# The last Strassen superunit of a two-layer block as 16 plain products in another stage

### What does this kernel compute?

```python
x = x + L0_xattn(layernorm(x), ctx)   # q, k rms-normed per head; 32 heads, 8 kv heads
x = x + L0_ffn(layernorm(x))          # 64 experts of rank 8, top 16, softmax gate
x = x + L1_xattn(layernorm(x), ctx)   # own rms norm inside; 32 heads, each with its k and v
x = x + L1_ffn(layernorm(x))          # silu(a) * b, 4-bit weights
# used in the change, in L1_xattn:
h_v = (key_value_states @ w_v.T).reshape(b, lk, H, DH)
```

### What does the change do?

`SUS` is 9 instead of 10: the last superunit (values of layer 1 for the last 8 heads) is gone from the projection stage. The same values are computed by 16 plain products `fill(k)`, each of 4 terms of 3 matmuls, 192 matmuls in all. Eight stand among the expert products, eight around the input norm of layer 1. For them the context (`F0_X`, `F0_Y`) and the weights (`F0_W`, `F0_V`) are loaded and split again in 16 chunks; the results go through ScalarE and `v_out` to `v1_d`. In the projection stage the key normalisation is given two more slots between its steps and one more superunit, and the context sums and low parts of superunit 0 are spread over more steps. Buffers in SBUF are laid out anew.

```diff
-SUS = 10
+SUS = 9
-    F0_R, F0_A, F0_B, F0_Q, F0_N = 0, 1, 5, 9, 12
+    F0_R, F0_A, F0_X, F0_W, F0_Y, F0_B, F0_V, F0_Q, F0_N = 0, 1, 5, 9, 13, 17, 21, 25, 28
...
-            return t // 5 if 1 <= n <= 3 and t >= 0 and t % 5 == 0 and t // 5 < 16 else None
+            return t // 5 if 1 <= n <= 4 and t >= 0 and t % 5 == 0 and t // 5 < 16 else None
...
+            def fill_store(k):
+                slot, b = k % 4, k % NB
+                act.wait_ge(fill_out, k + 1)
+                dst = v1_d[H - 2 * GH + GH * (k // NB):H - GH + GH * (k // NB), :, b, :].rearrange("h p n -> p h n")
+                act.dma_start(dst, heads4(v_out[:, slot, :])).then_inc(fill_stored[slot], 16)
+
+            def fill_evac(k):
+                act.wait_ge(fill_mm, k + 1)
+                if k >= 4:
+                    act.wait_ge(fill_stored[k % 4], 16 * (k // 4))
+                act.activation(v_out[:, k % 4, :], bank[:, 4 + k % 2, :], ACT.Copy).then_inc(fill_out, 1)
+                if k >= 1:
+                    fill_store(k - 1)
...
-                i = k0_turn(n, slot, 4)
+                i = k0_turn(n, slot, 6)
                 if i is not None:
                     dve.wait_ge(k_rstd, i + 1)
                     k_own = heads4(k_raw[:, i, :])
...
                     if n == 0 and s == 2:
+                        context_low(4)
+                    if n == 0 and s == 3:
                         context_sum((), 2, x[:, 4:6, :], x[:, 6:8, :], x[:, 4:6, :], ALU.subtract)
                         context_sum((1,), 2, stg[:, 4:6, :], x[:, 2:4, :], stg[:, 2:4, :], ALU.subtract)
-                        context_low(4)
+                    if n == 0 and s == 4:
                         context_low(5)
                         context_low(6)
+                    if n == 0 and s == 6:
                         dve.wait_ge(small_loaded, 16 * 7)
...
+            def fill(k):
+
+                c, b = k // NB, k % NB
+                if b == 0:
+                    wait_low(pe, f0_c, 0, (F0_W, F0_V)[c] + 3)
+                if k == 4:
+                    wait_low(pe, f0_c, 0, F0_Y + 3)
+                if k >= 2:
+                    pe.wait_ge(fill_out, k - 1)
+                if k in (8, 9):
+                    pe.wait_ge(zt_low, NB)
+                w = [(w_v[:, 0, kt, :], w_v[:, 1, kt, :]) if c == 0 else (wq_slot(0, 0, kt), wq_slot(0, 1, kt)) for kt in range(KT)]
+                product(pe, bank[:, 4 + k % 2, :], list(zip(wctx_tile(b), w))).then_inc(fill_mm, 1)
+
             router(0)
             experts(0)
             experts(1)
             ln_transpose(pe, 1, 4)
             ln_transpose(pe, 1, 5)
+            pe.wait_ge(ln_done, tiles_of(1, 4))
+            fill(0)
             experts(2)
             ln_transpose(pe, 1, 6)
             experts(3)
             ln_transpose(pe, 1, 7)
-            experts(4)
+            fill(1)
             router(1)
+            fill(2)
...
-            for b in range(5, NB):
+            for b in range(4, NB):
                 experts(b)
+            for k in range(3, NB):
+                fill(k)
...
-            for b in range(4):
-                ln_transpose(pe, 2, b, xw2)
+            fill(8)
+            ln_transpose(pe, 2, 0, xw2)
+            fill(9)
+            ln_transpose(pe, 2, 1, xw2)
+            fill(10)
+            ln_transpose(pe, 2, 2, xw2)
+            ln_transpose(pe, 2, 3, xw2)
+            fill(11)
             pe.wait_ge(ln_done, tiles_of(2, 4))
-
-            wait_low(pe, *q_weight(0, 0))
-            product(pe, bank[:, 0, :], [((w_q1[:, 0, 0, kt * P:(kt + 1) * P], w_q1[:, 0, 1, kt * P:(kt + 1) * P]), t)
-                                        for kt, t in enumerate(xn_half(0))]).then_inc(q1_mm, 1)
-            for b in range(4, NB):
-                ln_transpose(pe, 2, b, xw2)
+            queries(0, 0, 0)
+            fill(12)
+            ln_transpose(pe, 2, 4, xw2)
+            ln_transpose(pe, 2, 5, xw2)
+            fill(13)
+            ln_transpose(pe, 2, 6, xw2)
+            ln_transpose(pe, 2, 7, xw2)
+            fill(14)
             pe.wait_ge(ln_done, tiles_of(2, NB))
             queries(0, 0, 1)
             scores(0, 0, 0)
             queries(0, 1, 0)
             scores(0, 0, 1)
+            fill(15)
             queries(0, 1, 1)
```

More of the change, by code:

```diff
@@ L86, in two_layer_block @@
     v1_d = nc.dram_tensor("v1_d", (H, P, NB, P), F32).ap()
-    SU = [(l0_k, 0, "tok"), (l0_v, 0, "tok")] + [(l1_k, 2 * i, "head") for i in range(4)] + [(l1_v, 2 * i, "tok") for i in range(4)]
+    SU = [(l0_k, 0, "tok"), (l0_v, 0, "tok")] + [(l1_k, 2 * i, "head") for i in range(4)] + [(l1_v, 2 * i, "tok") for i in range(3)]
     SU_BANKS = (1, 3, 6, 7)
@@ L153, in two_layer_block @@
         kr = at("kr", [P, 2, TOK], R + 56 * KB)
[L154 to L157, removed]
+        w_o0 = at("w_o0", [P, 2, GH, D], R + 72 * KB, F32R)
+        sm0 = at("sm0", [P, GH, P], R + 64 * KB)
+        p0 = at("p0", [P, GH, P], R + 66 * KB)
+        p_t0 = at("p_t0", [P, 2, D], R + 68 * KB, F32R)
         o_t0 = at("o_t0", [P, 2, 2, D], R + 88 * KB, F32R)
@@ L194, in two_layer_block @@
-        sh = at("sh", [P, 3, D], R + 108 * KB, I32)
-        dq = at("dq", [P, 3, D], R + 114 * KB)
+        w_v = at("w_v", [P, 2, KT, D], R + 112 * KB, F32R)
+        v_out = at("v_out", [P, 4, D], 56 * KB)
+        o_t1 = at("o_t1", [P, 2, 2, 2, TOK], R + 24 * KB, F32R)
+        p_t1 = at("p_t1", [P, 2, D], R + 60 * KB)
+        q_t1 = at("q_t1", [P, 2, TOK], R + 64 * KB)
+        sm1 = at("sm1", [P, 2, 4, P], R + 72 * KB)
+        p1 = at("p1", [P, 2, 4, P], R + 76 * KB)
+        w_o1 = at("w_o1", [P, 2, 2, 2, D], R + 80 * KB, F32R)
@@ new lines, in two_layer_block @@
+        m1 = at("m1", [P, NB, P], R + 98 * KB)
+        v1 = at("v1", [P, 2, NB, P], R + 102 * KB)
+        w_q1 = at("w_q1", [P, 2, 2, D], R + 112 * KB, F32R)
+        k_t1 = at("k_t1", [P, 2, TOK], R + 120 * KB)
+        pk = at("pk", [P, 3, D], R, I32)
+        ps = at("ps", [P, 3, D], R + 6 * KB)
+        sh = at("sh", [P, 3, D], R + 12 * KB, I32)
+        dq = at("dq", [P, 3, D], R + 18 * KB)
+        h_t = at("h_t", [P, 2, 2, TOK], R + 24 * KB, F32R)
+        w_d = at("w_d", [P, 2, 2, D], R + 40 * KB, F32R)
@@ L196, in two_layer_block @@
+        sl = at("sl", [P, 2, HALF], R + 48 * KB)
+        hf = at("hf", [P, 2, HALF], R + 52 * KB)
+        w_u = at("w_u", [P, 2, 2, D], R + 112 * KB, F32R)
+        w_g = at("w_g", [P, 2, 2, D], R + 120 * KB, F32R)
         bank = top.enter_context(nc.psum_tensor("bank", [P, 8, 512], F32))
@@ L232, in two_layer_block @@
                 "s_max", "p_exp", "p_inv", "p_norm", "pt_mm", "pt_out", "pt_low", "v_high", "v_staged", "pv_mm", "ot_high", "ot_low", "o_mm", "x_added"))
[L233 removed]
+        (r_mm, r_out, sc_mm, sc_out, topk, sub_done, exp_done, gate_step, z_mm, z_out, z_gated, zt_mm, zt_high, zt_low, f0_mm, f0_added) = (
             sem("f0_" + n) for n in (
[L235 removed]
+                "r_mm", "r_out", "sc_mm", "sc_out", "topk", "sub", "exp", "gate_step", "z_mm", "z_out", "z_gated", "zt_mm", "zt_high", "zt_low", "mm", "added"))
         (q1_mm, q1_out, s1_mm, s1_biased, s1_masked, s1_max, s1_floor, p1_exp, p1_guard, p1_inv, p1_norm, pt1_mm, pt1_out,
@@ L240, in two_layer_block @@
                 "pt_mm", "pt_out", "pv_mm", "ot_high", "ot_low", "o_mm", "x_ready"))
+        fill_mm, fill_out = sem("fill_mm"), sem("fill_out")
+        fill_stored = [sem(f"fill_stored{i}") for i in range(4)]
         bias_loaded, k1_loaded, v1_loaded = ([sem(f"{n}_loaded{i}") for i in range(2)] for n in ("bias", "k1", "v1"))
@@ L448, in f0_dst @@
                 return w_r[:, part, :]
+            if i < F0_X:
+                return wq_slot(0, part, i - F0_A)
+            if F0_X <= i < F0_W:
+                return wctx[:, part, i - F0_X, 0:HALF]
+            if i < F0_Y:
+                return w_v[:, part, i - F0_W, :]
             if i < F0_B:
-                return wq_slot(0, part, i - F0_A)
+                return wctx[:, part, i - F0_Y, HALF:TOK]
+            if i < F0_V:
+                return wq_slot(1, part, i - F0_B)
             if i < F0_Q:
-                return wq_slot(1, part, i - F0_B)
+                return wq_slot(0, part, i - F0_V)
             return w_q1[:, (i - F0_Q) % 2, part, :]
@@ L457, in f0_src @@
                 return f0_r
+            if i < F0_X:
+                return f0_a[0, i - F0_A]
+            if i < F0_W:
+                return ctx_t[0, i - F0_X]
+            if i < F0_Y:
+                return l1_v[KVH - 2, i - F0_W]
             if i < F0_B:
-                return f0_a[0, i - F0_A]
+                return ctx_t[1, i - F0_Y]
+            if i < F0_V:
+                return f0_b[0, i - F0_B]
             if i < F0_Q:
-                return f0_b[0, i - F0_B]
+                return l1_v[KVH - 1, i - F0_V]
             return l1_q[i - F0_Q]
@@ L466, in f0_free, with wctx_tile @@
                 eng.wait_ge(q_mm, 56)
+            if i == F0_X + 2:
```

(77 more changed lines are left out.)

66 lines of the change are left out of this document (25 added, 41 removed).

### What did one profiled run look like?

How to read it: one execution, slowest core, us unless ns; L and a number is a source line. 1 busy time by engine, 2 the same in 40 slices (tenths; PEclk the granted TensorE clock), 3 DMA queues, 4 the chain that set the end, 5 groups by cost and what they waited for, 6 DMA issues and landing times.

```text
span 1747.2 us, 26898 instructions
## 1 busy us (share of the span) xinstructions
PE 1680.1 (96%) x8496; PEld 1405.5 (80%) x8496; DVE 1254.3 (72%) x2256; ACT 729.4 (42%) x1867; POOL 579.8 (33%) x436
## 2 busy tenths in 40 slices
PE   6999999998999999999998878999999999989998
PEld 5777888887788888888887767888888888868887
DVE  8787766765877777787888566666666666777775
ACT  4233322242544444454544336545445454542221
POOL 2454444434544545545543211111111111122221
PEclk9999999999999999999999989999999999989999
DMA  4364555543311111111101102322333323313231
GB/s 148 119 184 158 180 196 181 166 145 103 109 61 33 53 60 42 42 60 43 47 24 66 53 1 90 114 99 90 110 113 113 106 88 106 130 57 98 100 108 49
DMA packets 120679, 167.87 MB, mean 96 GB/s; under 512 B 9248, under 2 KB 62752, under 8 KB 120608
## 3 DMA queue, kind: packets, MB, share of 16 engines
q1 hardware_dynamic: 119712, 166.76, 29.5%
q10 hardware_dynamic: 896, 0.21, 0.1%
HBM read 122.89 MB, written 44.04 MB: 96 GB/s over the span
## 4 chain that ended last, share of the span: by engine, by line
PE 85%; DVE 9%; issue 3%; POOL 1%; ACT 1%; DMA 1%; SPq 0%; DVEq 0%; ACTq 0%; POOLq 0%
PE bank L298 24%; PE bank L300 23%; PE bank L299 23%; PE bank L326 5%; PE bank L1863 3%; PE bank L1654 3%; PE bank L1820 3%; DVE w_o L290 1%; DVE raw L1155 1%; DVE k_raw L1244 1%; POOL wop L402 1%; DMA raw<-l_k_dram 1%; DVE cb L1126 0%; DVE q_t L1197 0%; DVE x L1294 0%
## 5 line engine op out<-in xcount | busy, mean ns | idle before, releaser
L402 POOL TENSOR_TENSOR wop<-raw,wop 128x1024 fp32r<-128x1024 f32 x67 | 161.5, 2416 | 213.6 <-ACT wop L789 213.6
L298 PE MATMUL bank<-w_o,o_t 128*128 128x512 f32 x512 | 212.6, 415 | 1.4 <-DVE x L1294 1.4
L300 PE MATMUL bank<-w_o,o_t 128*128 128x512 f32 x512 | 201.3, 393 | 0.0
L299 PE MATMUL bank<-w_o,o_t 128*128 128x512 f32 x512 | 199.8, 390 | 0.0
L290 POOL TENSOR_TENSOR w_q<-raw,w_q 128x512 fp32r<-128x512 f32 x32 | 42.2, 1319 | 401.0 <-ACT w_q L286 401.0
L298 PE MATMUL bank<-wop,cb 128*128 128x512 f32 x336 | 134.8, 401 | 15.4 <-DVE p1t L1165 7.9
L789 ACT ACTIVATE wop<-raw 128x1024 fp32r<-128x1024 f32 x69 | 72.0, 1058 | 167.7 <-PE bank L300 162.1
L1521 DVE TENSOR_TENSOR x<-bank,x 128x512 f32<-128x512 f32 x128 | 88.1, 691 | 65.5 <-PE bank L300 64.5
L299 PE MATMUL bank<-wop,cb 128*128 128x512 f32 x336 | 132.9, 396 | 0.0
L300 PE MATMUL bank<-wop,cb 128*128 128x512 f32 x336 | 132.8, 395 | 0.0
L701 POOL TENSOR_TENSOR q_sq<-q_raw 128x512 f32<-128x512 f32 x64 | 71.2, 1113 | 164.1 <-ACT q_raw L802 164.1
(11 more groups left out here) (202 smaller groups left out, 4435.0 us busy)
## 6 DMA issues: line engine op xcount, KB each, us to landing
v_d<-stg SPq DMA_DIRECT2D x80, 256.0 KB, 2.6
k_d<-stg SPq DMA_DIRECT2D x64, 256.0 KB, 2.2
raw<-l_q_dram SPq DMA_DIRECT2D x64, 256.0 KB, 3.0
raw<-l_o_dram SPq DMA_DIRECT2D x64, 256.0 KB, 3.8
k_t<-k_d SPq DMA_DIRECT2D x32, 512.0 KB, 5.0
v<-v_d SPq DMA_DIRECT2D x32, 512.0 KB, 3.3
raw<-l_v_dram SPq DMA_DIRECT2D x20, 512.0 KB, 4.0
raw<-l_k_dram SPq DMA_DIRECT2D x19, 512.0 KB, 4.4
```

The costliest lines, as they stand in the source:

```text
L298: pe.matmul(dst, lh, rh, start=(first and k == 0), stop=False)
L299: pe.matmul(dst, lh, rl, start=False, stop=False)
L300: last = pe.matmul(dst, ll, rh, start=False, stop=(final and k == n - 1))
L402: eng.tensor_tensor(wop[:, g % RING, 1], raw_block(W_OPERAND[g % STEPS]), wop[:, g % RING, 0].bitcast(F32), ALU.subtract).then_inc(op_low, 1)
```

### What were the times without the change?

| what | value |
|---|---|
| median of 3 runs | 1750.05 us (1748.59 to 1752.57) |
| the profiled execution's own time / its span | 1749.37 us / 1747.2 us |
| TensorE (PE) busy | 1680.1 us (96%) |
| VectorE (DVE) busy | 1254.3 us (72%) |
| ScalarE (ACT) busy | 729.4 us (42%) |
| GpSimd (POOL) busy | 579.8 us (33%) |
| share of the chain that ended last: PE / DVE | 85% / 9% |

### Faster or slower?

Faster: a run takes 1.5% less time than it did.

| | before | after |
|---|---|---|
| median | 1750.43 us (1748.59 to 1752.57, 4 runs) | 1723.85 us (1722.65 to 1726.62, 4 runs) |
| span of the profiled execution | 1747.2 us | 1720.8 us |
| TensorE busy | 1680.1 us (96%) | 1672.7 us (97%) |
| mean granted clock | 0.985 | 0.994 |

The ratio is 0.9848, with a 95% interval of 0.9832 to 0.9863: 26.6 us faster.

A forecast was written before the change was run, and what follows sets the result against it. The prediction took TensorE to bound both stages that the change touches. Its terms, -37.7 + 43.1 - 18 - 12 - 2 = -26.6 us, led from 1750 to 1723 us, with a range of 1711 to 1739 us.

The forecast's parts named there:

- The removed superunit: Projection stage, TensorE busy without a gap: the 168 matmuls that go are worth 37.7 us, all on the path.
- The fills: Around the last experts and the second norm: 192 matmuls cost 43.1 us and hide 18 us of waits and clock.
- as the forecast had it (11 us): Gate (5.3 us) and second norm (6.1 us): fills right in front of both hide 11 us of waits.
- the 7 us counted: Stage with the fills: 7 us of clock regained because TensorE no longer pauses.
- three windows of 20 us: Poor stretches between 980 and 1060 us: 15.9 us idle, clock's shortfall on busy time some 8.3 us more.
- The new order of the projection stage: Projection stage: two more slots and later context sums take 12 us of waits and 2 us of clock.
- 12 of 16 us of waits: Projection stage: of 8.1 us behind the key normalisation and 7.9 us behind superunit 0's context sums, 12 us go.
- The strongest way to the other side, late chunks: Fills: sixteen added chunks come late through four raw slots, nothing hidden, order gains nothing: 1771 us; chance of slower 0.05.

### Why was the prediction right, and where its sum was not?

The main cause is two gains ahead of one cost. By matmuls alone the change is a loss: 192 in place of 168, 5.4 us more at 0.2245 us each. But the matmuls that went stood where TensorE was the limit, and those that came stand in large part where it was idle or at a low clock. In the profiled executions the projection stage ended 48.5 us sooner, 39.6 us by the superunit and 8.9 us by its new order, and what lies from the router to the end grew by only 21.8 us instead of 43.1 us. The difference is the 26.4 us between the two spans; the medians are 26.6 us apart.

The forecast was 1723 us and the measured time 1723.85 us. That close a hit is in part luck: one term stood in part on a wrong reason, and by the profiled executions the superunit was worth 1.9 us more than forecast, the hidden part of the fills 3.3 us more and the new order 5.1 us less, which cancel. The split is not known better than to some 5 us: by the ratios of times (each kernel against the kernel before, in the same rounds), the new order alone gave 14.5 us (10.9 to 18.2), which leaves 12.1 us for the exchange of the superunit for the fills. The exchange without the new order was not run.

- **The removed superunit, forecast 37.7 us: held.** With the new order of the projection stage alone and all 10 superunits, the stage ended at 429.1 us; in the changed kernel, without the last one, at 389.5 us. The superunit was worth 39.6 us.
- **The fills, forecast +43.1 us less 18 us hidden: right in kind, too small.** Measured, 43.1 - 21.8 = 21.3 us were hidden. The waits for the gate's outputs (5.3 us) and for the norm of layer 1 (6.1 us) are gone, and the idle time in the stage fell by 11.8 us (19.5 to 7.7 us), as the forecast had it (11 us). The clock gave more than the 7 us counted: on 110.5 us busy at 0.89 the shortfall was about 12 us, on 145.4 us at 0.99 about 1.5 us, some 10 us regained (an estimate from clocks of two digits). The forecast had counted the clock in three windows of 20 us only.
- **That it is the fills' matmuls, and not another part of the change: shown.** With each fill's 12 matmuls replaced by one small transpose, and the loads, splits, evictions and stores kept, TensorE waited 6.2 us for the norm and 3.3 us for the gate's outputs again, at a clock of 0.89.
- **That the place between the norm's steps matters: shown.** With the last eight fills in one lump ahead of the norm's transposes the kernel took 1737.36 us, 10.5 us more by the ratios, with 15.7 us idle and a clock of 0.96. The norm has two tiles in work, and VectorE stood still for 20.9 us beside the lump, since the next steps needed transposes that stood behind it.
- **A cost that the forecast left out.** With those small transposes in place of the matmuls, the router and all that follows took 796.0 us, against 787.9 us before. So with nothing to cover them, the fills' loads, splits, evictions and stores and their places in the queues are worth about 8 us (not split further), and the matmuls then add 13.7 us.
- **The new order of the projection stage, forecast 14 us in all: the size nearly right by the ratio, the reason in part wrong.** The step that failed is that more slots between the steps of the key norm, and later context sums, would take 12 of 16 us of waits. The waits for the key norm stayed at 7.7 of 8.1 us, and the 7.9 us behind the context sums became 5.6 us in two. With the old slots put back the kernel took 1724.88 us, the same. The waits for the key norm are a queue order: GpSimd's small power (1.0 us) stands behind a low part that waits up to 9.2 us for ScalarE. Putting the power ahead brought 1716.63 us; with both low parts of the boundary behind the powers the wait fell to 1.4 us, and to 0.7 us with the old slots.
- **Where the order's gain did come from.** From the context sums of superunit 0: put back, 1729.5 us, 6.3 us more by the ratios; only 2.6 us of that are waits, and the clock from 20 to 55 us fell from 0.95 to 0.85. And from the end of the last superunit, which the forecast did not count at all: put back, 1733.37 us, with waits of 3.0, 1.3 and 1.1 us. Its exact worth stays open, 8 us by the spans and 12 us by the ratios.
- **The strongest way to the other side, late chunks: did not occur.** The only wait of a fill for its chunks is 0.5 us.

### What carries over to other kernels?

A scheme that saves matmuls pays where TensorE is the limit; where it idles anyway, plain products that stand between the waiting steps can be nearly half free, as 21.3 of 43.1 us here. When a small step waits, look at what stands ahead of it in its engine's queue before giving it more time: the power for the key norm stood behind another instruction and TensorE waited 7.7 us, and spreading the norm's steps over more slots changed nothing. And when a stage has pauses, count the clock on the busy time behind them, not only the pauses: with the power put ahead, 4.1 us of waits went and the time fell by 8.2 us by the ratios, as the clock from 110 to 165 us rose from 0.94 to 1.00. With the power ahead of both low parts of a boundary, and with two more orders of this kind (two transposes of the gated outputs ahead of a fill, ScalarE's residual updates in its idle time), the kernel took 1707.19 us.

### What did the runs show of the hardware?

TensorE's clock after a pause. In the changed kernel, after a pause of 3.2 us in superunit 0, matmuls of 512 columns start 0.43 us apart at a granted clock of 0.50, the lower of the two levels (1.2 GHz); from 45.65 us on they start 0.23 us apart at 1.00, the higher one (2.4 GHz). From the windows and the timeline (start, duration):

```profile
42.60:45.33 2.73, 2.69 (x6) 2.15 (x7) 2.73 (x1) 0.00 (x0) 2.16 (x1) 0.50 0.62 187
45.65:55.00 9.35, 9.35 (x43) 7.74 (x42) 7.28 (x12) 1.06 (x1) 2.40 (x1) 1.00 0.68 225
...
42.64 0.76 PE L306 MATMUL bank<-wop,cb 128*128 128x512 f32 x1 [3.22 <-issue]
...
44.48 0.63 PE L307 MATMUL bank<-wop,cb 128*128 128x512 f32 x1
44.91 0.63 PE L308 MATMUL bank<-wop,cb 128*128 128x512 f32 x1
...
46.34 0.39 PE L307 MATMUL bank<-wop,cb 128*128 128x512 f32 x1
46.56 0.39 PE L308 MATMUL bank<-wop,cb 128*128 128x512 f32 x1
```

VectorE and GpSimd stand in each other's way. With two GpSimd sums of 2.40 and 3.37 us beside them, three VectorE sums of 128x1024 took 7.92 us instead of 3.92 us; and a scaling of 128x512 that started 0.08 us behind a GpSimd low part of 2.35 us took 2.82 us, against 0.68 us where no GpSimd sum ran. The Trainium skill, "SBUF — State Buffer", section "Summary: rules for kernel authors", says that where a VectorE instruction has two inputs in SBUF and a GpSimd instruction reads SBUF, the second one to issue is blocked until the first finishes. The trace agrees: the scaling, the second to start, ended 0.55 us behind the low part (108.74 + 2.82 against 108.66 + 2.35 us), close to the 0.68 us that it takes alone.
